# Moving the down products of two shared tiles behind the experts, with attention by pairs, filler matmuls and a new order of turns

**Profiler page.** How to read it: one execution, slowest core, us unless ns; L and a number is a source line. 1 busy time by engine, 2 the same in 40 slices (tenths; PEclk the granted TensorE clock), 3 DMA queues, 4 the chain that set the end, 5 groups by cost and what they waited for, 6 DMA issues and landing times.

```text
span 1246.6 us, 16334 instructions
## 1 busy us (share of the span) xinstructions
PE 1113.1 (89%) x6419; PEld 667.1 (54%) x6436; DVE 801.9 (64%) x1411; ACT 588.3 (47%) x887; POOL 165.1 (13%) x163
## 2 busy tenths in 40 slices
PE   3549889789899787999999999999999999999993
PEld 2325445445454343444444446777778778775441
DVE  4577887988988954532441234676676676773765
ACT  3745765884777753530220223555555555552210
POOL 0000010000000000000057600000000000001776
PEclk8669899899898988999999999999999999999997
DMA  8150140116004207470035572999999999984776
GB/s 327 54 185 18 35 152 18 34 67 254 18 1 139 81 34 193 157 324 1 1 144 207 194 216 72 295 290 309 310 302 302 302 273 283 279 209 163 224 225 206
DMA packets 181388, 215.03 MB, mean 172 GB/s; under 512 B 90816, under 2 KB 126272, under 8 KB 180800
## 3 DMA queue, kind: packets, MB, share of 16 engines
q1 hardware_dynamic: 171072, 180.43, 48.2%
q0 software_dynamic: 10240, 33.56, 8.2%
HBM read 125.62 MB, written 67.37 MB: 155 GB/s over the span
## 4 chain that ended last, share of the span: by engine, by line
PE 68%; DVE 13%; ACT 5%; DMA 5%; DVEq 3%; POOL 3%; issue 2%; SPq 1%; ACTq 0%; POOLq 0%
PE banks L1381 20%; PE banks L1334 13%; PE banks L1393 10%; PE banks L1359 7%; PE banks L1168 4%; PE banks L1302 3%; DMA rows_mem<-expert_rows,small_u 2%; POOL rows_mem L680 2%; PE banks L1143 2%; DVE small L1467 2%; PE banks L1190 2%; PE banks L1038 1%; ACT arena L713 1%; DVE small L1431 1%; DVEq L1466 1%
## 5 line engine op out<-in xcount | busy, mean ns | idle before, releaser
L1381 PE MATMUL banks<-rows_mem,arena 128*128 128x256 f16 (+1 forms) x2304 | 256.8, 273 | 1.0 <-issue 1.0
L1381 PEld LDWEIGHTS banks<-rows_mem,arena 128*128 128x128 f16 (+1 forms) x2304 | 234.4, 106 | 25.7 <-issue 1.2
L1334 PE MATMUL banks<-rowsT_mem,arena 128*128 128x512 f16 x924 | 203.6, 381 | 0.4 <-DVE arena L1771 0.4
L1334 PEld LDWEIGHTS banks<-rowsT_mem,arena 128*128 128x128 f16 x924 | 90.5, 98 | 110.9 <-issue 2.4
L680 POOL DMA_INDIRECT rows_mem<-expert_rows,small_u x64 | 71.8, 1122 | 454.6 <-DMA expert_rows<-arena 435.4
L1393 PE MATMUL banks<-arena 128*128 128x512 f16 (+1 forms) x576 | 129.7, 379 | 0.4 <-DVE arena L1938 0.4
L1359 PE MATMUL banks<-arena 128*128 128x512 f16 x528 | 114.8, 379 | 0.1
L949 ACT ACTIVATE arena<-banks 128x512 f32<-128x512 f32 x44 | 26.2, 595 | 173.8 <-PE banks L1334 173.8
L1006 ACT ACTIVATE arena<-banks 128x256 f32<-128x256 f32 (+1 forms) x96 | 36.7, 382 | 129.4 <-PE banks L1381 127.5
L1393 PEld LDWEIGHTS banks<-arena 128*128 128x128 f16 (+1 forms) x576 | 56.2, 98 | 61.9 <-issue 0.8
L1771 DVE SCALAR_TENSOR_TENSOR arena<-banks,arena 128x512 f32<-128x512 f32 x44 | 30.4, 690 | 90.5 <-ACT arena L949 89.4
(11 more groups left out here) (200 smaller groups left out, 1553.4 us busy)
## 6 DMA issues: line engine op xcount, KB each, us to landing
dispatched_rows<-arena SPq DMA_DIRECT2D x4, 4096.0 KB, 15.8
expert_rows<-arena SPq DMA_DIRECT2D x32, 512.0 KB, 5.6
rows_mem<-in_L_ffn_w_gate_dram SPq DMA_DIRECT2D x16, 704.0 KB, 6.5
rows_mem<-in_L_ffn_w_up_dram SPq DMA_DIRECT2D x16, 704.0 KB, 7.7
arena<-in_L_ffn_w_gate_dram SPq DMA_DIRECT2D x16, 704.0 KB, 5.8
arena<-in_L_ffn_w_up_dram SPq DMA_DIRECT2D x16, 704.0 KB, 7.4
shared_pairs<-arena SPq DMA_DIRECT2D x3, 2816.0 KB, 24.3
rows_mem<-in_L_ffn_w_down_dram SPq DMA_DIRECT2D x16, 512.0 KB, 4.6
```

Source lines behind the costliest of these rows:

```text
L1334: last = pe.matmul(bank[gate_bank(b, c) + w], wt[:, wp, j, c * P:(c + 1) * P], XRT[:, b, xp, j, :], start=(n == 0 and j == 0), stop=(n == ...
L1381: last = pe.matmul(bank[2 + c][0:fn, w * CAP:(w + 1) * CAP], wt[:, wp, j, f0:f0 + fn], erT[s][:, xp, j, :], start=(n == 0 and j == 0), sto ...
```

**Starting point.**

| what | value |
|---|---|
| time, median of 3 runs | 1247.81 us (1244.06 to 1250.76) |
| the profiled execution's own time | 1248.44 us |
| span of its profile | 1246.6 us |
| TensorE matmuls | 1113.1 us busy, 89% of the span |
| VectorE | 801.9 us, 64% |
| ScalarE | 588.3 us, 47% |
| GpSimd | 165.1 us, 13% |

**Reference program.**

```python
def layernorm(x): ...
def expert_forward(xe, guw, dw): ...

def l1_ffn(inp, w_norm, w_router, w_gate, w_up, w_down, sw_gate, sw_up, sw_down, w_shared_gate):
    x = rmsnorm(inp) * w_norm
    x = x.reshape(T, H)
    probs = softmax(x @ w_router)
    w_topk, sel = top_k(probs, 4)
    ...
    buf = zeros((E, CAP + 1, H)).at[sorted_e, dest].set(x[tok])[:, :CAP]
    g = einsum('ech,ehf->ecf', buf, w_gate)
    u = einsum('ech,ehf->ecf', buf, w_up)
    y = einsum('ecf,efh->ech', silu(g) * u, w_down)
    out = zeros((T, H)).at[tok].add(y[sorted_e, minimum(pos, CAP - 1)] * wv[:, None])
    sh = silu(x @ sw_gate) * (x @ sw_up) @ sw_down
    out = out + sigmoid(x @ w_shared_gate) * sh
    return inp + out

x = x + tanh(g_xattn[0]) * l0_xattn(layernorm(x), fside, ctx)
x = x + tanh(g_ffn[0]) * l0_ffn(layernorm(x), w_up, w_down)
x = x + tanh(g_xattn[1]) * l1_xattn(layernorm(x), ctx, Wq, bq, Wk, bk)
x = x + tanh(g_ffn[1]) * l1_ffn(layernorm(x), ...)
```

**Modification.** The down products of tiles 2 and 3 of batch 2 are no longer computed ahead of the experts. ScalarE copies their activations to memory that the experts leave alone (hKept), and TensorE computes them behind the gate and up products of batch 3, ahead of that batch's own four down tiles. VectorE spreads the last 25 gathered blocks over six tiles in place of four. The normed rows of stage C are made, transposed and mixed by pairs of tiles and not by all four. In stage A of the first batch, TensorE runs 115 matmuls whose result is not used (keep_clock), 512 columns of bfloat16 each, ahead of certain waits. ScalarE loads its table without waiting for the gates, and takes the gates' tanh behind the first normed rows. In stage A, VectorE finds the row scales of the first operand before it scales the second one. All strings of turns are new; among other things, the splits of the 11 down pieces of the shared weights (s) come later, among the rows of batch 3 (r) and the first shared chunks (d).

```diff
--- before.py
+++ after.py
@@ -39,34 +39,35 @@
 TURNS = {
...
 }
@@ -83,6 +84,7 @@
 SHARED_PIECES = GATE_PIECES + [(2, c * D, D) for c in range(FSC)]
 NP = len(SHARED_PIECES)
 AHEAD = 3
+KEPT = (2, 3)
 FCH = [(0, 128), (128, 128), (256, 96)]
 SLOTS = E * CAP
 NGR = 11
@@ -163,6 +165,7 @@
         q_s = sem("q_s")
         q_bc = sem("q_bc")
         q_inv = sem("q_inv")
+        q_scaled = sem("q_scaled")
         q_magic = sem("q_magic")
         q_intT = sem("q_intT")
         q_lhs = sem("q_lhs")
@@ -431,6 +434,8 @@
         ey = [part(17408 + 1024 * s, 1024).rearrange("p (c h) -> p c h", c=2) for s in range(2)]
 
         grow = [rows_mem[:, 512 * s:512 * (s + 1)] for s in range(NGR)]
+        hKept = {t: mem.bitcast(F16).rearrange("p (a j t) -> p a j t", a=2, j=FSC)
+                 for t, mem in zip(KEPT, (part(25088, FSC * P), rows_mem[:, 6400:6400 + FSC * P]))}
         hS2 = part(5632, FSC * SEQ).bitcast(F16).rearrange("p (a j t) -> p a j t", a=2, j=FSC)
         siluS2 = part(11264, 1536).rearrange("p (s c) -> p s c", s=3)
@@ -615,7 +620,7 @@
             store_expert(E - 1, 1)
             for T in range(NT):
                 sp.wait_ge(combined, TOPK * (T + 1))
-                if T >= TPB * EARLY:
+                if T >= TPB * EARLY - len(KEPT):
                     sp.wait_ge(s_added, T + TPB + 1)
                 sp.dma_start(out[T // TPB, (T % TPB) * P:(T % TPB + 1) * P, :], xtile(T)).then_inc(final_out, 16)
             sp.wait_ge(final_out, 16 * NT)
@@ -646,9 +651,11 @@
 
             def roots_c():
                 for b in range(BATCH):
-                    pool.wait_ge(c_var, b + 1)
-                    pool.tensor_tensor(rstd["c"], veps["c"], mhalf4, ALU.pow).then_inc(c_root, 1)
-                    yield
+                    for u in range(0, TPB, 2):
+                        pool.wait_ge(c_var, 2 * b + u // 2 + 1)
+                        pool.tensor_tensor(rstd["c"][:, u:u + 2], veps["c"][:, u:u + 2], mhalf4[:, u:u + 2],
+                                           ALU.pow).then_inc(c_root, 1)
+                        yield
 
             def roots_r():
                 for b in range(BATCH):
@@ -687,11 +694,15 @@
         @block.scalar
         def _(act):
             act.wait_ge(const_in, 16)
-            act.wait_ge(gates_in, 64)
-            act.activation(tg[:, 0:1], gates[:, 0:1], ACT.Tanh)
-            act.activation(tg[:, 2:3], gates[:, 1:2], ACT.Tanh)
-            act.activation(tg[:, 1:2], gates[:, 2:3], ACT.Tanh)
-            act.activation(tg[:, 3:4], gates[:, 3:4], ACT.Tanh).then_inc(tanh_ready, 1)
+            act.activation(tg[:, 0:1], tab[:, 0:1], ACT.Tanh)
+            act.drain()
+
+            def gates_tanh():
+                act.wait_ge(gates_in, 64)
+                act.activation(tg[:, 0:1], gates[:, 0:1], ACT.Tanh)
+                act.activation(tg[:, 2:3], gates[:, 1:2], ACT.Tanh)
+                act.activation(tg[:, 1:2], gates[:, 2:3], ACT.Tanh)
+                act.activation(tg[:, 3:4], gates[:, 3:4], ACT.Tanh).then_inc(tanh_ready, 1)
 
             def ternary():
                 act.wait_ge(wb_in, 32)
@@ -733,6 +744,8 @@
                     for t in range(TPB):
                         act.activation(xnA[:, t, :], xtile(TPB * b + t), ACT.Identity, bias=nb["a"][:, t:t + 1],
                                        scale=rstd["a"][:, t:t + 1]).then_inc(a_xn, 1)
+                        if b == 0 and t == TPB - 1:
+                            gates_tanh()
                         yield
                     act.wait_ge(q_inv, 4 * b + 1)
                     magic_rows(xnA[:, 0, :], 0)
@@ -892,22 +905,19 @@
                         act.activation(probT[:, :, t * P:(t + 1) * P], bank[6 + t % 2].rearrange("p (j t) -> p j t", j=TPB),
                                        ACT.Copy).then_inc(c_pT, 1)
                         yield
-                    act.wait_ge(c_nb, b + 1)
-                    for t in range(TPB):
-                        if t >= 2:
-                            act.wait_ge(c_xnT, TPB * b + t - 1)
-                        act.activation(xnC[:, t % 2, :], xtile(TPB * b + t), ACT.Identity, bias=nb["c"][:, t:t + 1],
-                                       scale=rstd["c"][:, t:t + 1]).then_inc(c_xn, 1)
-                        yield
-                        if t >= 1:
-                            act.wait_ge(c_xnT, TPB * b + t)
-                            act.activation(xnCT[:, :, (t - 1) * P:t * P], bank[6 + (t - 1) % 2].rearrange("p (j t) -> p j t", j=DC),
+                    for u in range(0, TPB, 2):
+                        act.wait_ge(c_nb, 2 * b + u // 2 + 1)
+                        for t in (u, u + 1):
+                            if t >= 2:
+                                act.wait_ge(c_xnT, TPB * b + t - 1)
+                            act.activation(xnC[:, t % 2, :], xtile(TPB * b + t), ACT.Identity, bias=nb["c"][:, t:t + 1],
+                                           scale=rstd["c"][:, t:t + 1]).then_inc(c_xn, 1)
+                            yield
+                        for t in (u, u + 1):
+                            act.wait_ge(c_xnT, TPB * b + t + 1)
+                            act.activation(xnCT[:, :, t * P:(t + 1) * P], bank[6 + t % 2].rearrange("p (j t) -> p j t", j=DC),
                                            ACT.Copy).then_inc(c_xT, 1)
                             yield
-                    act.wait_ge(c_xnT, TPB * (b + 1))
-                    act.activation(xnCT[:, :, (TPB - 1) * P:], bank[6 + (TPB - 1) % 2].rearrange("p (j t) -> p j t", j=DC),
-                                   ACT.Copy).then_inc(c_xT, 1)
-                    yield
 
             def rows_r():
                 for b in range(BATCH):
@@ -1013,6 +1023,9 @@
             act.wait_ge(gu_in[0], 32)
             for piece in GU_PIECES:
                 split_high(0, piece, gu_hi)
+            act.wait_ge(s_h, FSC * EARLY + 2)
+            for t in KEPT:
+                act.activation(hKept[t], hS[:, :, :, t * P:(t + 1) * P], ACT.Copy)
             for i in range(0, E // 2 - 1):
                 for s in range(2):
                     expert_act(2 * i + s, s, True)
@@ -1038,8 +1051,15 @@
                     last = pe.transpose(bank[n % 2][:, t * P:(t + 1) * P], src[:, t, j * P:(j + 1) * P], ident)
                 last.then_inc(a_T, 1)
 
+            def keep_clock(n):
+                for i in range(n):
+                    pe.matmul(bank[5], tab[:, 0:P // 2].bitcast(BF16), tab[:, 0:2 * P].bitcast(BF16),
+                              start=(i == 0), stop=(i == n - 1))
+
             def stage_a():
                 for b in range(BATCH):
+                    if b == 0:
+                        keep_clock(20)
                     pe.wait_ge(a_fside_in, 16 * (b + 1))
                     wait(pe, a_out, TPB * b)
                     for n in range(DC):
@@ -1047,6 +1067,8 @@
                             pe.wait_ge(a_max, 12 * b + n - 1)
                         column(b, n, fs_buf, n)
                         yield
+                    if b == 0:
+                        keep_clock(5)
                     pe.wait_ge(a_xn, TPB * (b + 1))
                     for n in range(DC, 2 * DC):
                         pe.wait_ge(a_max, 12 * b + n - 1)
@@ -1057,13 +1079,19 @@
                         pe.wait_ge(a_max, 12 * b + n - 1)
                         column(b, n, cx_buf, n - 2 * DC)
                         yield
+                    if b == 0:
+                        keep_clock(6)
                     pe.wait_ge(q_s, 2 * b + 1)
                     spread(bank[0], rs_col, DC).then_inc(q_bc, 1)
                     yield
                     spread(bank[1], s_col, DC).then_inc(q_bc, 1)
                     yield
+                    if b == 0:
+                        keep_clock(20)
                     for t in range(2 * TPB):
                         pe.wait_ge(q_magic, 16 * b + t + 1)
+                        if t == 1:
+                            pe.wait_ge(q_scaled, b + 1)
                         if t >= 2:
                             pe.wait_ge(q_lhs, 12 * b + t - 1)
                         rows = xnA[:, t, :] if t < TPB else fs_buf[:, t - TPB, :]
@@ -1086,14 +1114,20 @@
                                              intsT[:, j, SEQ:2 * SEQ], start=(j == 0), stop=(j == DC - 1))
                         last.then_inc(q_mm, 1)
                         yield
+                    if b == 0:
+                        keep_clock(14)
                     pe.wait_ge(a_act, b + 1)
                     for j in range(CC):
                         column(b, j, actA, j)
                         yield
+                    if b == 0:
+                        keep_clock(10)
                     pe.wait_ge(q_s, 2 * b + 2)
                     spread(bank[0], rs_col, CC)
                     spread(bank[0][:, CTX:2 * CTX], s_col, CC).then_inc(q_bc, 1)
                     yield
+                    if b == 0:
+                        keep_clock(18)
```

(134 more changed lines are left out.)

**After the run.** Run time went down by 1.7%.

The changed kernel took 1227.64 us (median, 1225.82 to 1227.91) against 1248.66 us before on the same chip, a ratio of 0.983 (95% interval 0.981 to 0.985): 21 us, or 1.7%, faster. The profiled span went from 1246.6 to 1226.1 us.

The account below looks back on a forecast made before the run. TensorE was taken as the limit up to the experts' end, with the gathers behind it. Gains of 14 + 3 + 2 + 5 + 5 = 29 us gave a likeliest time of 1219 us, range 1206 to 1234.

Parts of the forecast that it names:

- the direction: Whole kernel: the change makes it faster, chance 0.93; 0.04 within 0.5%, 0.03 slower.
- the main term: Ahead of the first expert: two half down tiles of batch 2 leave TensorE, so experts and gathers start 14.3 us earlier.
- the sum: Whole kernel: expected gains of 14 + 3 + 2 + 5 + 5 = 29 us, nothing counted for the other turns.
- The move: Two down tiles go behind the experts, where TensorE has room while VectorE adds gathered blocks; almost all of 14 us stays.
- The fillers: Between 30 and 60 us: unused matmuls hold TensorE's granted clock above 0.61 and may save 5 us.
- the risk that fillers run into the work that follows: Between 30 and 60 us: the 5 us saving is less where filler matmuls run into following work; no size given.
- The start: First batch: table load without its wait starts normed rows about 3 us earlier; second scaling leaves the row-scale path, 2 us.
- Attention by pairs: Last attention: TensorE idles 6.18 us for normed rows; working by pairs of tiles fills an estimated 5 us.

**Why the direction and the main term held, and where the sum missed.**

The forecast was 1219 us (1206 to 1234), 29 us faster; measured were 1227.64 us, 21 us faster. The main cause of the gain is the move of the two down tiles. With them put back ahead of the experts the changed kernel took 1241.1 us in place of 1227.8, and with the move alone the old kernel took 1235.1 us in place of 1248.9: 13.3 and 13.8 us.

- **The move: 14 us forecast, 13 to 14 measured.** The step was that TensorE sets the pace up to the experts, that the first expert's weights are there in time, and that TensorE has room behind the experts while VectorE still adds gathered blocks. All three show in the trace after: the first expert's weights are split at 731.4 and the expert starts at 739.04 without a wait, and TensorE ends 5.8 us ahead of the last addition. The same work costs time in one place and nothing in the other because a different engine's chain ends last there.
- **The fillers: 5 us of gain forecast, 4.7 us of loss measured. This is the step that failed.** Without any of the 115 unused matmuls the kernel took 1223.1 us, without the last 22 alone 1220.0, against 1227.8 with all. The forecast took the lower granted clock (0.61 between 30 and 60 us) as time that could be won. The clock did rise, to 0.77, but in that stretch ScalarE was busy for 26 to 27 of the 30 us before and after, and the addition that ends the first stage of the first batch began at 75.45 us without fillers and at 75.09 with them: 0.4 us won. The forecast named the risk that fillers run into the work that follows only in a half sentence, and did not look at where TensorE stands when it reaches them. The last 22 come behind an instruction that itself waits 8.04 us, so they start at 85.17 us, when the idle time is over, and hold ready rows until 91.82. They take 6.82 us; the 16 products of the first rotation behind them take 3.63 us in place of 5.75 without these 22, but also 3.63 without any filler.
- The Trainium skill (TensorE: Matmul & The Clock Gate, What's actually happening) says that the slow clock is the default state and that activity lifts it; the trace agrees, as the first nine intervals between the 22 fillers are 0.43 us and the last twelve 0.22. By the back-to-back gaps that the Trainium skill (TensorE: Matmul & The Clock Gate, Wait — 56ns, not 53.3ns?) has for 512 columns, 426.7 and 215.7 ns, 22 fillers would take, as an estimate, 9.4 us at the lower level or 4.7 at the higher; the trace has 6.82, part at each.
- **Half of what the last 22 fillers cost is not their delay.** Of the 7.8 us, 3.1 are seen at the last mix of the attention. Another 3.9 appear between the third shared chunk and the down products of batch 0, where TensorE stood idle for 2.37 us inside the products of the router, which picks the experts, and ran at a lower granted clock behind them; without these 22 neither was there. The forecast had no such term, and the program has no wait at that place. The idle time stands ahead of the router's 181st product whenever all 115 fillers are there, ahead of the 167th with none and nowhere with 93, and a transfer on the instruction queue begins about when it does (at 522.6 us, TensorE stops at 522.8). So it is, as far as the traces show, a load of instructions whose place depends on how many stand ahead of it; no run moved it alone.
- **The start: 3 and 2 us forecast, 6 us seen, 3 kept.** The first quantized rows came at 28.10 us in place of 34.05, more than forecast. But ScalarE's new turns put the sums over the ternary weights, which were done in its idle time before, partly ahead of these rows (it stood 10.06 us for a load until 25.64) and partly ahead of the Silu that ends the stage's first half. At the end of the stage 3.1 us were left, 0.4 of them by the fillers. The forecast had counted nothing for such a shift.
- **Attention by pairs: 5 us forecast, 10 seen, about half kept.** From the last addition of stage B to the last mix, TensorE and VectorE took 26.9 us before and 16.7 after: the idle 6.18 us were filled, and half of the transposes (8 of 16, at 464.63 us) now run before that addition. What follows is set by another chain, the last batch's normed rows and the first shared products on VectorE. With the down splits put back ahead of these, TensorE waited 10.19 us and the kernel took 1231.8 us. So the later splits, for which the forecast counted nothing, keep some 4 us of the pairs' gain, and the waits among the first shared chunks (1.42 and 2.24 us, and the lower clock behind them) take back some of the rest.

**What to carry to other kernels.**

Move work from a stretch that its engine limits into one where another engine's chain ends last, and check two things in the trace: that the stage which now starts sooner has its inputs by then, and that the receiving engine still ends first. A low granted clock is time to be won only where TensorE sets the pace: read in the same row how long the other engines are busy. If filler matmuls are tried, look at the instruction in front of them in TensorE's own order: a filler behind a waiting instruction starts when the idle time is over. Time won at one engine ahead of a hand-over counts only as far as the next engine's chain lets it, so look for the instruction that releases the next stage before adding gains up. And before a gain or loss of a few us is given to an edit, see whether an idle time that the program does not ask for has come, gone or moved.

**What the runs showed of the hardware that was not expected.**

- The gathers' tail, from the first gather to the end of the span, took 98.4 us before, 99.8 after, 100.0 with the tiles put back and 95.9 with the move alone. It varies by 4 us and does not follow the number of tiles that TensorE has there; the 1.3 us that the lead lost at the tail after the change are within that scatter.
- TensorE stood idle for 2.06 to 2.44 us in the middle of the router's 192 products in seven of the eight traces, at a place where the program has no wait. In each of the seven a transfer of 16384 bytes on the instruction queue begins about 2.5 us before TensorE goes on. The place is the same product in traces that reach it up to 5.4 us apart, and it differs with the number of matmuls ahead: the 169th in the kernel before and with the move alone, the 181st with 115 fillers, the 167th with the new order and no fillers. In the eighth trace, with 93 fillers, the transfer begins at 519.8 us, as the router ends, and no idle time is seen.
- In the kernel after, this idle time of 2.37 us was followed by a stretch with a granted clock of 0.66 (525 to 530 us), that is partly at the lower of its two levels, although TensorE had been busy without a break from 500.86 until then. The five chunks behind it took 27.60 us, against 26.1 (2.17 and 23.91 us) in the run without the last 22 fillers. It is not so each time: with the down splits put back an idle time of 2.10 us at the same product was followed by a granted clock of 1.00 (529 to 534 us).
- The two copies of the kept activations took 2.54 us each on ScalarE (128 x 2816, float16 to float16) and cost no time: they lie among the first expert's splits, and ScalarE is idle for 6.20 us after the last of these, until TensorE's first products of that expert.
